# Joined stage of a graph network kernel: the gate's halves copied raw, one Silu over both, and both Silu of the convolution behind it

## The chip, the cores and the metric

One Trainium2 chip, one of its cores. The metric is the device time of one execution in microseconds; of several runs the median is given. TensorE (PE) multiplies matrices, VectorE (DVE) does elementwise work and scans, ScalarE (ACT) evaluates functions, GpSimd (POOL) issues the gathers, SyncE (SP) issues most other transfers. Engines run their own instructions in order and wait for each other by semaphores.

## The reference, cut to what matters

The input x (6250 nodes, 256 features) is normalised, goes through a graph layer and a mixing layer, is added up, and then goes through a layer of 8 experts. The graph layer has two branches that don't depend on each other: attention over 100,000 edges, and a selective scan over the nodes sorted by their degree. The change is in the scan branch:

```
xz = xs @ in_proj_w.T
xc, z = jnp.split(xz, 2, axis=-1)
xp = jnp.pad(xc, ((K - 1, 0), (0, 0)))
xc = sum((xp[k:k + n] * conv_w[:, k] for k in range(K))) + conv_b
xc = jax.nn.silu(xc)
...
y = y + xc * D_param
y = y * jax.nn.silu(z)
return y @ out_proj_w.T
```

## The kernel before, in words

Four stages run one after the other: `stage_project`, `stage_both`, `stage_mix` and `stage_experts`. `stage_both` is the joined stage: it runs the scan branch and the edge branch together, on the same engines.

Nodes are padded to 6272 and cut into 14 chunks of 448. For each chunk the scan branch goes through 16 states, one per step (`s`, 0 to 15), and each of these 224 steps also handles one group ("quad") of 4 x 128 edges. Features lie on 128 partitions in two halves, so a chunk's tile is 128x896 and one half is 128x448. The order of work is written out by hand in the four functions named `chunk`, one for each of TensorE, ScalarE, VectorE and GpSimd (SyncE has one too). What is done in a step s of chunk g:

- VectorE (`chunk`, L1348): adds scores for the quad of the next step (`score_sum`, L1306), weighs the gathered rows of this step's quad (`weigh`, L1335, which waits for `exponential`), then `leaky`, `drives` (L1270), `logits` for the next quad (L1322), two scans (L1278), adds to the sums of a tile (`gather_up`, L1343, which waits for TensorE's `sum_rows`), `read_out` (L1286). In steps 6 and 7 it does the convolution of the next chunk, one half each (L1241, L1244); in 14 and 15 it makes dt and u of the next chunk.
- ScalarE (`chunk`, L1090): `decays` of the next step (L1025, two Exp), `distance` (L1050), `exponential` (L1073, one Exp for the next quad), `weigh_last` (L1084), `one_hot` (L1057), `save` (L1029, waits for both scans of this step), `bring` (L1066, copies TensorE's work bank to `g_sel`). Then, in some steps, a piece of the next chunk's preparation: in 5 and 6 `conv_in`, **in 7 and 8 `gate` (L983) and `conv_out` (L989), one half each**, in 9 `split_high` (L995, L998), in 10 and 11 `dt_in`, then the logarithm up to step 13.
- TensorE (`chunk`, L897): `sum_rows` (L890), `target_scores` (L853), `turn_one_hot` (L867, into the one PSUM work bank `m_work_ps`), `spread_b` (L814), `add` of the step before (L829, into `y_ps`), then a wait for `bring`, then the preparation that shares the work bank: in steps 5 to 8 `in_proj` (L795), in 9 `x_proj` (L803, needs both halves of the convolution's output), in 10 and 11 `dt_proj` (L809); last `spread_c` (L818).
- GpSimd (`chunk`, L736): gathers the rows of a quad four ahead (L746), after TensorE has summed the quad that held the buffer (`settle`, L66), and at its step 14 splits the next chunk's projection (`split_low`, L727 to L733).

The work bank is handed to and fro: `in_proj` of step 8 (z, second half) waits for `bring` and for the first `gate` to have read the bank, and `gate` waits for `in_proj`. ScalarE holds one set of function tables at a time; Exp, Silu and Ln need a load of theirs where another set is in, and Copy, Identity and Abs come without a load of their own. These loads (ACT_TABLE_LOAD) are put in by the compiler, and the profile gives them the line of the instruction that follows.

Chunks 1 to 13 are prepared inside the steps of the chunk before; chunk 0 is prepared ahead of the loop (L1133 to L1147).

Of the kernel before, what the change touches and what calls it, by code (L numbers as in the profile page):

```python
# [18 lines left out]
ACT = mybir.ActivationFunctionType  # L19
# [5 lines left out]
H2 = D // P  # L25
# [4 lines left out]
CH = TT * TILES  # L30
# [9 lines left out]
START = 1  # L40
# [5 lines left out]
def sb(nc, ctx, name, shape, dt=F32):  # L46
    return ctx.enter_context(nc.sbuf_tensor(name, shape, dt))


def ps(nc, ctx, name, shape, dt=F32):  # L50
    return ctx.enter_context(nc.psum_tensor(name, shape, dt))


def sems(nc, ctx, stage, names):

    made = [nc.alloc_semaphore(name=f"{stage}_{n}") for n in names.split()]
    for sem, n in zip(made, names.split()):
        if n.rstrip("0123456789") not in FROM_ZERO:
            nc.sync.sem_inc(sem, START)  # L59
    return made  # L60
# [454 lines left out]
def stage_both(nc, a, t):  # L515
    with ExitStack() as ctx:
        def two(name, shape, dt=F32):
            return [sb(nc, ctx, f"m_{name}{c}", shape, dt) for c in range(2)]
# [24 lines left out]
        zs, xc, dt = two("zs", [P, H2, CH]), two("xc", [P, H2, CH]), two("dt", [P, H2, CH])  # L543
# [18 lines left out]
        first = sb(nc, ctx, "g_first", [NT, 4])  # L562
# [36 lines left out]
        work_ps = ps(nc, ctx, "m_work_ps", [P, 512])  # L599
# [3 lines left out]
        st_ps = ps(nc, ctx, "g_st_ps", [P, 512])  # L603
        acc_ps = ps(nc, ctx, "g_acc_ps", [P, PAIRS, 512])

        (w_ok, pick_in, pick_ok, aexp_ok, aneg_ok, state0, rows_in, xs_mm, xs_ok, xz_mm, xz_ok, kept, keep_ok, tap, z_ok, xc_ok, dbc_mm,
         dbc_ok, rest_ok, parts_ok, dt_mm, pre_ok, nabs_ok, ex_ok, ex1_ok, lg_ok, resid, sum_ok, dt_ok, u_ok, skip_ok, yg_ok,
         yrow_mm, yrow_ok, y_out) = sems(
            nc, ctx, "m", "w_ok pick_in pick_ok aexp_ok aneg_ok state0 rows_in xs_mm xs_ok xz_mm xz_ok kept keep_ok tap z_ok xc_ok "
            "dbc_mm dbc_ok rest_ok parts_ok dt_mm pre_ok nabs_ok ex_ok ex1_ok lg_ok resid sum_ok dt_ok u_ok skip_ok yg_ok "  # L610
            "yrow_mm yrow_ok y_out")
        b_mm, c_mm, decay_ok, drive_ok, scanned, hc_ok, hc_used, saved = sems(
# [20 lines left out]
        def there(g, s):  # L633

            return not isinstance(g, int) or 0 <= g * STATES + s < QUADS
# [322 lines left out]
        def _(act):  # L958
# [20 lines left out]
            def gate(g, c, m, ahead=True):  # L979
                act.wait_ge(xz_mm, START + 4 * g + m + 3)  # L980
                if ahead:
                    act.wait_ge(yg_ok, START + g - 1)
                nc.scalar.activation(zs[c][:, m, :], work_ps[:, 0:CH], ACT.Silu).then_inc(z_ok, 1)  # L983

            def conv_out(g, c, k, ahead=True):
                act.wait_ge(tap, START + 8 * g + 4 * k + 4)
                if ahead:
                    act.wait_ge(yg_ok, START + g - 1)
                nc.scalar.activation(xc[c][:, k, :], conv[:, k, :], ACT.Silu, bias=vecs[:, k, TAPS:TAPS + 1]).then_inc(xc_ok, 1)  # L989
# [29 lines left out]
            def decays(g, c, s):  # L1019
                if s == 0:  # L1020
                    act.wait_ge(dt_ok, START + g + 1)
                if there(g, s - 2):
                    act.wait_ge(scanned, START + 2 * quad_no(g, s - 2) + 2)
                for k in range(H2):
                    nc.scalar.activation(decay[s % 2][:, k, :], dt[c][:, k, :], ACT.Exp, scale=a_neg[:, k, s:s + 1]).then_inc(decay_ok, 1)  # L1025

            def save(g, s):
                act.wait_ge(scanned, START + 2 * quad_no(g, s) + 2)
                nc.scalar.activation(state[:, :, s:s + 1], h_t[:, :, CH - 1:CH], ACT.Copy).then_inc(saved, 1)  # L1029
# [7 lines left out]
            def one_hot_waits(g, s):  # L1037
                if there(g, s):
                    act.wait_ge(target_in[s % 2], START + 16 * PAIRS * (g * (STATES // 2) + s // 2 + 1))
                    if there(g, s - 2):  # L1040
                        act.wait_ge(selT_ok, START + quad_no(g, s - 2) + 1)
                        act.wait_ge(st_mm, START + quad_no(g, s - 2) + 1)
                        act.wait_ge(turn_mm, START + quad_no(g, s - 2) + 1)

            def distance(g, s):
                if not there(g, s):
                    return
                for b in range(PAIRS):
                    cols = slice(b * PAIR * P, (b + 1) * PAIR * P)
                    nc.scalar.activation(away[:, s % 2, cols], target[:, s % 2, cols], ACT.Abs,  # L1050
                                         bias=slot_minus[:, bass.ds(quad_no(g, s) * PAIRS + b, 1)]).then_inc(away_ok, 1)

            def one_hot(g, s):
                if not there(g, s):
                    return
                act.wait_ge(away_ok, START + PAIRS * (quad_no(g, s) + 1))
                nc.scalar.activation(selT[:, s % 2, :], away[:, s % 2, :], ACT.Relu, scale=-1.0, bias=ones[:, 0:1]).then_inc(selT_ok, 1)  # L1057
# [10 lines left out]
            def exponential(g, s):  # L1068
                if not there(g, s):
                    return  # L1070
                q, n = slot_use(g, s)
                act.wait_ge(logit_ok, START + quad_no(g, s) + 1)
                nc.scalar.activation(got[:, q, :, D:D + HEADS], logit[:, q].rearrange("p (m h) -> p m h", m=QUAD), ACT.Exp,  # L1073
                                     bias=shift[:]).then_inc(exp_ok, 1)

            def weigh_last(g, s):

                if not there(g, s):
                    return
                q, n = slot_use(g, s)  # L1080
                act.wait_ge(exp_ok, START + quad_no(g, s) + 1)
                for h in range(HEADS):
                    feats = got[:, q, BY_DVE, h * FO:(h + 1) * FO]
                    last = nc.scalar.activation(feats, feats, ACT.Identity, scale=got[:, q, BY_DVE, D + h:D + h + 1])  # L1084
                last.then_inc(weighed_act, 1)

            def after(g, s):
                return (g, s) if s < STATES else (g + 1, s - STATES)

            def chunk(g, c, first, final):  # L1090
                for s in range(STATES):
                    if there(*after(g, s + 3)):
                        one_hot_waits(*after(g, s + 3))
                    if s + 1 < STATES:
                        decays(g, c, s + 1)
                    elif not final:
                        decays(g + 1, 1 - c, 0)
                    distance(*after(g, s + 3))
                    exponential(*after(g, s + 1))
                    weigh_last(*after(g, s + 1))  # L1100
                    one_hot(*after(g, s + 3))
                    save(g, s)
                    bring(*after(g, s + 2))
                    if s in (1, 2) and not first:
                        out_row(g - 1, s - 1)
                    if not final:
                        if s in (3, 4):
                            turned(g + 1, s - 3)
                        if s == 5:
                            carry(g + 1)  # L1110
                        if s in (5, 6):
                            conv_in(g + 1, s - 5)
                        if s in (7, 8):
                            gate(g + 1, 1 - c, s - 7, not first)
                            conv_out(g + 1, 1 - c, s - 7, not first)
                        if s == 9:
                            split_high(g + 1, 1 - c, not first)
                        if s in (10, 11):
                            dt_in(g + 1, s - 10)
                        if s == 11:  # L1120
                            exp_dt(g + 1)
                        if s == 12:
                            one_dt(g + 1)
                        if s == 13:
                            log_dt(g + 1)
# [11 lines left out]
                conv_in(0, m)  # L1137
            for m in range(2):
                gate(0, 0, m, False)
                conv_out(0, 0, m, False)  # L1140
            split_high(0, 0, False)
            for k in range(H2):
                dt_in(0, k)
# [21 lines left out]
        def _(dve):  # L1165
# [122 lines left out]
            def gated(g, c):  # L1288
                dve.wait_ge(hc_used, START + STATES * (g + 1))
                dve.wait_ge(yg_ok, START + g)  # L1290
                dve.wait_ge(yrow_mm, START + 2 * g)
                dve.wait_ge(z_ok, START + 2 * g + 2)
                nc.vector.tensor_tensor(yg[:], y_ps[:, :, 0:CH], zs[c][:], ALU.mult).then_inc(yg_ok, 1)

            st = st_ps[:, 0:QUAD * CODE].rearrange("p (j c) -> p j c", c=CODE)
# [1302 lines left out]
```

## Time and profile before

| what | us |
|---|---|
| median of 3 runs | 4398.98 (4398.97 to 4408.35) |
| the profiled execution | 4402.53 |
| its span, first to last instruction | 4400.1 |
| stretch of the joined stage's 14 chunks | 752 to 2265 |
| busy over the span: TensorE, VectorE | 3398.0, 2918.2 |
| busy over the span: ScalarE, GpSimd | 2058.8, 1826.4 |

The profile is of one execution. Times in the rows are from the start of the span. A row of the timeline gives start, duration, engine, line, operation, output<-input, and in brackets the idle time of the engine just before and what ended it. "x4" means that many instructions merged into a row; their common duration is given. Rows of the groups give total busy time and the mean of one in ns.

### The profile page before, as it was taken

The numbers are of one execution on the slowest core, as the hardware profiler recorded it, in microseconds if no ns is written. First come the engines' busy times: TensorE is split into PE (matmuls) and PEld (weight loads), VectorE is DVE, ScalarE is ACT, GpSimd is POOL, SyncE is SP. The second block draws the span as 40 slices with busy tenths as digits, with TensorE's granted clock in tenths as the row PEclk, the third lists the DMA queues.
The fourth block names the chain that finished last, engine by engine and source line by source line (L and its number), as shares of the span: only waits on it lengthen the run. The fifth ranks groups of instructions, "written<-read, shape, count | busy, mean of one in ns | idle before, by whom it ended". The sixth has DMA issues, their size and how long they took to land. (4 is left out here: it accounts for less than half of the span.)

```text
span 4400.1 us, 77111 instructions
## 1 busy us (share of the span) xinstructions
PE 3398.0 (77%) x17592; PEld 2285.8 (52%) x17593; DVE 2918.2 (66%) x5843; ACT 2058.8 (47%) x4324; POOL 1826.4 (42%) x2018
## 2 busy tenths in 40 slices
PE   7887303777887888777873588888888289999998
PEld 5666202555555555555542355555555156666666
DVE  5666833999999999999985576666666233333333
ACT  3332614788878877777872122232322023333333
POOL 0000044777776767677772243443433112222222
PEclk8888555999999999999997789898989589999999
DMA  2221213444444544444576112121220432222221
GB/s 66 63 67 55 90 59 87 119 123 122 121 126 121 124 118 122 118 121 121 126 112 154 45 38 63 38 67 48 53 59 26 157 107 32 33 33 34 34 32 28
DMA packets 383506, 358.70 MB, mean 82 GB/s; under 512 B 169267, under 2 KB 342965, under 8 KB 382948
## 3 DMA queue, kind: packets, MB, share of 16 engines
q1 hardware_dynamic: 297524, 178.07, 16.1%
q0 software_dynamic: 68944, 161.55, 15.5%
q10 hardware_dynamic: 16704, 15.45, 1.3%
q8 instruction: 111, 1.82, 0.2%
q14 instruction: 223, 1.83, 0.1%
HBM read 281.34 MB, written 73.61 MB: 81 GB/s over the span
## 5 line engine op out<-in xcount | busy, mean ns | idle before, releaser
L746 POOL DMA_INDIRECT g_got<-t_table,g_idx x896 | 1007.4, 1124 | 266.9 <-issue 246.5
L890 PE MATMUL g_acc_ps<-g_got,g_sel 128*128 128x260 f32 x1792 | 476.1, 412 | 181.8 <-DVE g_got L1335 135.3
L1278 DVE TENSOR_TENSOR_SCAN m_h<-m_decay,m_state,m_drive 128x448 f32<-128x448 f32 x448 | 502.7, 1163 | 10.4 <-issue 3.5
L890 PEld LDWEIGHTS g_acc_ps<-g_got,g_sel 128*128 128x128 f32 x1792 | 355.7, 203 | 295.1 <-issue 224.6
L2361 PE MATMUL e_h_ps<-e_w,e_xT 128*128 x848 | 401.8, 597 | 29.8 <-SPq L2311 29.8
L2384 PE MATMUL e_y_ps<-e_w,e_hT 128*128 x1696 | 383.8, 379 | 0.8 <-DVE e_y L2502 0.8
L829 PE MATMUL m_y_ps<-m_hc,m_ident 128*128 128x448 f32 x896 | 381.7, 548 | 1.0 <-DVE m_hc L1286 1.0
L2384 PEld LDWEIGHTS e_y_ps<-e_w,e_hT 128*128 128x128 f32 x1696 | 314.0, 190 | 39.7 <-issue 1.4
L199 POOL DMA_INDIRECT t_xs<-r_xrows,r_rank_i x49 | 47.7, 974 | 604.4 <-DVE r_rank_i L489 589.8
L1025 ACT ACTIVATE m_decay<-m_dt,m_a_neg 128x448 f32<-128x448 f32 x448 | 273.3, 659 | 48.2 <-DMA g_target<-in_targets 16.2
L2331 POOL COPY e_at<-e_who 128x1 int32 (+1 forms) x106 | 19.2, 181 | 666.4 <-ACT e_wy L2434 661.8
L2502 DVE TENSOR_TENSOR e_y<-e_y_ps,e_b 128x256 f32<-128x256 f32 x106 | 45.0, 424 | 318.6 <-PE e_y_ps L2384 318.6
L1270 DVE TENSOR_TENSOR m_drive<-m_u,m_b_ps 128x896 f32<-128x896 f32 x224 | 241.6, 1078 | 6.8 <-issue 6.8
L1286 DVE TENSOR_TENSOR m_hc<-m_h,m_c_ps 128x896 f32<-128x896 f32 x224 | 241.7, 1079 | 0.4
L1084 ACT ACTIVATE g_got<-g_got 128x64 f32<-128x64 f32 x896 | 238.4, 336 | 7.3
L2492 DVE TENSOR_TENSOR e_h<-e_h_ps,e_b 128x512 f32<-128x512 f32 x212 | 142.0, 689 | 137.7 <-issue 80.9
L1335 DVE TENSOR_TENSOR g_got<-g_got 128x768 f32<-128x768 f32 x224 | 213.4, 953 | 29.2 <-ACT g_got L1073 28.4
L829 PEld LDWEIGHTS m_y_ps<-m_hc,m_ident 128*128 128x128 f32 x896 | 176.0, 197 | 96.4 <-issue 93.2
L2361 PEld LDWEIGHTS e_h_ps<-e_w,e_xT 128*128 128x128 f32 x848 | 145.8, 192 | 133.8 <-issue 133.6
L2416 ACT ACTIVATE e_h<-e_h 128x512 f32<-128x512 f32 x212 | 132.8, 626 | 175.2 <-DVE e_h L2492 175.2
L1050 ACT ACTIVATE g_away<-g_target,g_slot_minus 128x256 bf16<-128x256 int32 x448 | 200.3, 495 | 0.8 <-DMA g_target<-in_targets 0.8
L1343 DVE TENSOR_TENSOR g_agg<-g_agg,g_acc_ps 128x260 f32 x448 | 184.6, 412 | 16.7 <-PE g_acc_ps L890 15.4
(419 smaller groups left out, 7201.8 us busy)
## 6 DMA issues: line engine op xcount, KB each, us to landing
g_target<-in_targets SPq DMA_DIRECT2D x448, 128.0 KB
e_w<-in_ffn_W SPq DMA_DIRECT2D x16, 1024.0 KB, 10.8
g_got<-t_table,g_idx POOLq DMA_INDIRECT x896
e_rows<-t_xd ACTq DMA_DIRECT2D x106, 130.0 KB, 2.1
g_idx<-in_edges SPq DMA_DIRECT2D x448, 2.0 KB
t_table<-p_tab SPq DMA_DIRECT2D x14, 462.0 KB, 4.5
p_x<-in_xT SPq DMA_DIRECT2D x14, 448.0 KB, 5.2
t_xnT<-p_xn SPq DMA_DIRECT2D x14, 448.0 KB, 2.7
```

What stands on the lines that cost most here:

```text
L746: nc.gpsimd.indirect_dma_start(out=got[:, q, m, :], out_offset=None, in_=t["table"], in_offset=bass.IndirectOffsetOnAxis(ap=idx[:, q, m, 0 ...
L829: last = nc.tensor.matmul(y_ps[:, k, 0:CH], ident[:], hc[s % 2][:, k, :], start=(s == 0), stop=(s == STATES - 1))
L890: last = nc.tensor.matmul(acc_ps[:, b, 0:D + HEADS], sel[:, s % 2, b * PAIR + m, :], got[:, q, b * PAIR + m, 0:D + HEADS], start=(m == 0), ...
L1025: nc.scalar.activation(decay[s % 2][:, k, :], dt[c][:, k, :], ACT.Exp, scale=a_neg[:, k, s:s + 1]).then_inc(decay_ok, 1)
L1050: nc.scalar.activation(away[:, s % 2, cols], target[:, s % 2, cols], ACT.Abs, bias=slot_minus[:, bass.ds(quad_no(g, s) * PAIRS + b, 1)]).t ...
L1084: last = nc.scalar.activation(feats, feats, ACT.Identity, scale=got[:, q, BY_DVE, D + h:D + h + 1])
L1270: nc.vector.tensor_tensor(drive[:], u[:], over_halves(b_ps[:, 0:CH]), ALU.mult).then_inc(drive_ok, 1)
L1278: nc.vector.tensor_tensor_scan(h_t[:, k, :], decay[s % 2][:, k, :], drive[:, k, :], state[:, k, s:s + 1], ALU.mult, ALU.add).then_inc(scan ...
L1286: nc.vector.tensor_tensor(hc[s % 2][:], h_t[:], over_halves(c_ps[:, 0:CH]), ALU.mult).then_inc(hc_ok, 1)
L1335: nc.vector.tensor_tensor(feats, feats, got[:, q, 0:BY_DVE, D:D + HEADS].unsqueeze(3).to_broadcast([P, BY_DVE, HEADS, FO]), ALU.mult).then ...
L2361: last = nc.tensor.matmul(h_ps[:, 2 * q + n, :], xT[q][:, k, :], w1[:, e, k * HID + n * 512:k * HID + (n + 1) * 512].rearrange("p e n -> p ...
L2384: last = nc.tensor.matmul(y_ps[:, 0:D], hT[j % 2][:, c, :], w2[:, e, c * D:(c + 1) * D].rearrange("p e n -> p (e n)"), start=(c == 0), sto ...
```

## The change

Both `gate` calls copy their half of z from PSUM without a function. In step 8, after the second, a new `gate_silu` applies Silu in place to both halves at once and signals a new semaphore `zs_ok`, for which `gated` on VectorE now waits. Both halves of `conv_out` follow it in step 8; none is left in step 7. The preparation of chunk 0 is ordered the same way.

```
-                nc.scalar.activation(zs[c][:, m, :], work_ps[:, 0:CH], ACT.Silu).then_inc(z_ok, 1)
+                nc.scalar.activation(zs[c][:, m, :], work_ps[:, 0:CH], ACT.Copy).then_inc(z_ok, 1)
+
+            def gate_silu(g, c):
+                act.wait_ge(z_ok, START + 2 * g + 2)
+                nc.scalar.activation(zs[c][:], zs[c][:], ACT.Silu).then_inc(zs_ok, 1)
...
                         if s in (7, 8):
                             gate(g + 1, 1 - c, s - 7, not first)
-                            conv_out(g + 1, 1 - c, s - 7, not first)
+                        if s == 8:
+                            gate_silu(g + 1, 1 - c)
+                            for k in range(H2):
+                                conv_out(g + 1, 1 - c, k, not first)
...
             for m in range(2):
                 gate(0, 0, m, False)
-                conv_out(0, 0, m, False)
+            gate_silu(0, 0)
+            for k in range(H2):
+                conv_out(0, 0, k, False)
...
-                dve.wait_ge(z_ok, START + 2 * g + 2)
+                dve.wait_ge(zs_ok, START + g + 1)
```

## Rows read from the trace of the kernel before

**Rows 1.** Busy time of the stretch that the joined stage takes. Columns: stretch, its length, busy us by engine.

```profile
752.00:2265.00 1513.00, 1220.69 (x6994) 788.75 (x6992) 1421.37 (x2328) 1191.76 (x2876) 1082.27 (x1103) 0.96 0.49 121
```

**Rows 2.** Groups by line in 752 to 2265, ScalarE: busy and mean ns, then idle before.

```profile
L1025 ACT ACT_TABLE_LOAD x39 | 50.0, 1283 | 0.7
...
L983 ACT ACT_TABLE_LOAD x26 | 33.4, 1283 | 0.5
...
L983 ACT ACTIVATE m_zs<-m_work_ps 128x448 f32<-128x448 f32 x26 | 14.1, 543 | 16.0 <-PE m_work_ps L795 16.0
...
L1009 ACT ACTIVATE m_ex<-m_nabs 128x896 f32<-128x896 f32 x13 | 12.4, 951 | 0.4
```

**Rows 3.** Waits in 752 to 2265, VectorE: us in total, times, longest.

```profile
DVE g_got L1335 <- ACT g_got L1073: 24.8, 41, 1.2
DVE g_agg L1343 <- PE g_acc_ps L890: 15.4, 32, 0.9
```

**Rows 4.** Timeline of ScalarE, steps 7 and 8 of one chunk: start us, us, instruction.

```profile
1260.24 0.54 ACT L983 ACTIVATE m_zs<-m_work_ps 128x448 f32<-128x448 f32 x1 [0.56 <-PE m_work_ps L795]
...
1262.66 1.23 ACT L1025 ACTIVATE m_decay<-m_dt,m_a_neg 128x448 f32<-128x448 f32 x2
...
1264.59 0.29 ACT L1073 ACTIVATE g_got<-g_logit,g_shift 128x16 f32<-128x16 f32 x1
...
1266.59 0.57 ACT L1066 ACTIVATE g_sel<-m_work_ps 128x512 f32<-128x512 f32 x1
1267.18 1.28 ACT L983 ACT_TABLE_LOAD   x1
1269.03 0.54 ACT L983 ACTIVATE m_zs<-m_work_ps 128x448 f32<-128x448 f32 x1 [0.56 <-PE m_work_ps L795]
1269.46 0.66 ACT L989 ACTIVATE m_xc<-m_conv,m_vecs 128x448 f32<-128x448 f32 x1
...
1271.44 1.23 ACT L1025 ACTIVATE m_decay<-m_dt,m_a_neg 128x448 f32<-128x448 f32 x2
...
1273.37 0.29 ACT L1073 ACTIVATE g_got<-g_logit,g_shift 128x16 f32<-128x16 f32 x1
```

**Rows 5.** Timeline of VectorE, the same steps.

```profile
1262.62 0.17 DVE L1322 SCALAR_TENSOR_TENSOR g_logit<-g_st_ps,g_lr 128x16 f32<-128x16 f32 x1
1262.83 2.19 DVE L1278 TENSOR_TENSOR_SCAN m_h<-m_decay,m_state,m_drive 128x448 f32<-128x448 f32 x2
...
1266.67 0.95 DVE L1335 TENSOR_TENSOR g_got<-g_got 128x768 f32<-128x768 f32 x1
...
1272.66 0.16 DVE L1306 TENSOR_TENSOR g_z<-g_got,g_st_ps 128x16 f32<-128x16 f32 x1
1273.69 0.96 DVE L1335 TENSOR_TENSOR g_got<-g_got 128x768 f32<-128x768 f32 x1 [0.88 <-ACT g_got L1073]
```

**Rows 6.** Timeline of TensorE, steps 8 and 9 of that chunk.

```profile
1264.79 1.67 PE L829 MATMUL m_y_ps<-m_hc,m_ident 128*128 128x448 f32 x4
1267.22 1.77 PE L795 MATMUL m_work_ps<-m_xsT,m_w_in 128*128 128x448 f32 x4 [0.76 <-ACT g_sel L1066]
...
1276.00 1.76 PE L803 MATMUL m_work_ps<-m_xc,m_w_dbc 128*112 128x448 f32 x4 [1.33 <-ACT g_sel L1066]
...
1277.78 1.92 PE L890 MATMUL g_acc_ps<-g_got,g_sel 128*128 128x260 f32 x8
```

**Rows 7.** Timeline of GpSimd and VectorE, from step 10 to step 14 of that chunk.

```profile
1279.87 0.19 POOL L66 TENSOR_TENSOR g_token<-g_token 128x1 f32<-128x1 f32 x1 [3.14 <-PE g_acc_ps L890]
...
1289.09 1.02 POOL L727 TENSOR_TENSOR m_rest<-m_dbc,m_parts 32x448 f32<-32x448 f32 x1 [2.94 <-DMA g_got<-t_table,g_idx]
...
1302.36 0.17 DVE L1306 TENSOR_TENSOR g_z<-g_got,g_st_ps 128x16 f32<-128x16 f32 x1 [1.02 <-issue]
```

**Rows 8.** Timeline of ScalarE and GpSimd, before the first chunk.

```profile
722.72 0.54 ACT L995 ACTIVATE m_dbc<-m_work_ps 112x448 f32<-112x448 f32 x1 [1.91 <-PE m_work_ps L803]
...
747.36 1.02 POOL L727 TENSOR_TENSOR m_rest<-m_dbc,m_parts 32x448 f32<-32x448 f32 x1 [2.71 <-DMA g_got<-t_table,g_idx]
```

More of the change, by code:

```diff
@@ L604, in stage_both @@
         acc_ps = ps(nc, ctx, "g_acc_ps", [P, PAIRS, 512])
-        (w_ok, pick_in, pick_ok, aexp_ok, aneg_ok, state0, rows_in, xs_mm, xs_ok, xz_mm, xz_ok, kept, keep_ok, tap, z_ok, xc_ok, dbc_mm,
+        (w_ok, pick_in, pick_ok, aexp_ok, aneg_ok, state0, rows_in, xs_mm, xs_ok, xz_mm, xz_ok, kept, keep_ok, tap, z_ok, zs_ok, xc_ok, dbc_mm,
          dbc_ok, rest_ok, parts_ok, dt_mm, pre_ok, nabs_ok, ex_ok, ex1_ok, lg_ok, resid, sum_ok, dt_ok, u_ok, skip_ok, yg_ok,
          yrow_mm, yrow_ok, y_out) = sems(
-            nc, ctx, "m", "w_ok pick_in pick_ok aexp_ok aneg_ok state0 rows_in xs_mm xs_ok xz_mm xz_ok kept keep_ok tap z_ok xc_ok "
+            nc, ctx, "m", "w_ok pick_in pick_ok aexp_ok aneg_ok state0 rows_in xs_mm xs_ok xz_mm xz_ok kept keep_ok tap z_ok zs_ok xc_ok "
             "dbc_mm dbc_ok rest_ok parts_ok dt_mm pre_ok nabs_ok ex_ok ex1_ok lg_ok resid sum_ok dt_ok u_ok skip_ok yg_ok "
```

## The prediction

> **What bounds the kernel now.** I read four views in this order. First the busy time of the stretch from 752 to 2265 us, in which the joined stage runs its 14 chunks: VectorE is busy 1421 of 1513 us, ScalarE 1192, TensorE 1221 [rows 1]. VectorE is the bound, and whatever ScalarE saves counts only where VectorE or TensorE waits for it. Second, ScalarE's groups: 39 table loads before the decays (3 per prepared chunk, 13 chunks), 26 before the gate, each 1.283 us [rows 2]. Third, VectorE's waits: 24.8 us for the exponential on ScalarE, in 41 waits, about 1.9 us per prepared chunk, and 15.4 us for TensorE's sums [rows 3]. So ScalarE does reach the path, for a few microseconds per chunk. Fourth, the timelines of one chunk show where. The exponential that follows step 7's gate starts at 1264.59, 1.80 us after its input (1262.62 + 0.17), and is done at 1264.88; VectorE needs it at 1266.67 and does not wait [rows 4, 5]. After step 8's gate the exponential starts at 1273.37, ends at 1273.66, and VectorE, done with its score sum at 1272.82, starts weighing at 1273.69 after 0.88 us of idle time [rows 4, 5]. From there ScalarE is the late one: TensorE waits 1.33 us for its copy `bring` before x_proj and only then sums the rows of step 10 (1277.78) [rows 6]; GpSimd, waiting 3.14 us for that sum, starts the next gather at 1279.87, splits the parts at 1289.09, and VectorE waits 1.02 us for the gather behind that at 1302.36 [rows 7]. **The path crosses ScalarE at the end of step 8**, not in step 7.
>
> **Step 7, what is taken away.** Now: gate at 1260.24, then Silu of the convolution, a table load, decays at 1262.66 [rows 4]. After: a Copy (I take the 0.54 us of the Silu it replaces, same tile and source), then decays at once. Two activations on end start 0.43 apart (1269.03 to 1269.46), so decays start at about 1260.68: 1.98 us earlier. The Silu load ahead of the gate goes too, but is worth nothing: it ran while ScalarE waited for in_proj and ended 0.56 us before it, as in step 8 (1267.18 to 1268.46, gate at 1269.03) [rows 4]. VectorE did not wait here, so the 1.98 us is only a lead, and it has to be carried into step 8.
>
> **How much of the lead is carried.** The exponential cannot start before VectorE's logits end at 1262.79, so 1.80 us at most pass. `save` cannot start before the two scans end at 1265.02, so `bring` (1266.59) starts no earlier than about 1265.2 and ends near 1265.8. TensorE then has its own queue ahead of in_proj: the additions into y_ps run from 1264.79 to 1266.46 [rows 6]. So in_proj can move from 1267.22 to 1266.46 and no further: TensorE's idle time there, 0.76 us, is what the lead can win. Gate 1 starts 0.76 us earlier. I take 0.8, as matmuls overlap a little.
>
> **Step 8, what is added.** Now from the start of the gate to the decays: 1271.44 - 1269.03 = 2.41 us [rows 4]. After, in order on one engine: Copy 0.54 and gap 0.02; a table load for Silu 1.28 and gap 0.01, which nothing hides, because it comes behind the Copy that had to wait for in_proj; Silu over both halves, 128x896, for which the row with this shape has 0.951 [rows 2], less the 0.11 overlap, 0.84; Silu of the convolution half 0, 0.66 less 0.10, 0.56; half 1 with its gap 0.68; the load for Exp with its gaps 1.30. The sum is 5.23, so 2.82 us more. The new wait on z_ok is covered by the load in between: I take nothing for it, and its upper end is one overlap lost, 0.1. The wait on the second tap of half 1 costs nothing (those taps ended in step 7). TensorE's wait for z_ok gets the Copy in place of a Silu of the same length; x_proj, which needs xc_ok, stands at 1276.00, 4 us behind. VectorE's wait for zs_ok comes in the next chunk. No DMA and nothing on the queues of SP and GpSimd is moved.
>
> **Net.** 2.82 - 0.8 = 2.0 us later per chunk at the decays of step 9, just where VectorE already waits, so its 0.88 us becomes 2.9. Does anything behind absorb it? `bring`, x_proj and the sum of step 10 are on ScalarE's own chain and move by 2.0, and so does the GpSimd chain released by that sum, which is what VectorE waits for at 1302.36 [rows 6, 7]. Both chains shift alike, so I take nothing as absorbed. Thirteen chunks are prepared in the loop: 13 x 2.0 = 26 us. The first chunk's preparation gets about 2.8 us longer too, but is free: its projection is copied at 722.72 and its next user, GpSimd's split, starts at 747.36, held by a gather [rows 8]. If that cover were gone it would cost 2.8.
>
> The profiled execution took 4402.5 us, 3.5 above the median of the runs, 4399.0; with 26 us it would be 4428.5, and against the median I forecast **4425 us**. Bounds: nothing of the lead carried, 2.82 x 13 = 37, gives 4436; all of it carried, 2.82 - 1.98 = 0.84 each, gives 4410.
>
> A sentence on a page: the Trainium skill, "ScalarE: Activation LUTs", section "What ACT_TABLE_LOAD costs", gives about 1283 ns for the load and about 1380 ns of drain, 2.66 us per switch; here the load agrees, but from the end of the Silu (1270.12) to the decays (1271.44) there are 1.32 us in all, so no drain shows [rows 4]. By the page's figure, as an estimate, step 8 would add 4.2 and the sum would be about 13 x 3.4 = 44 us. The measurement decides.
>
> **Rivals.**
> (a) ScalarE's work in total decides: **faster**. The place is ScalarE's in-order queue over steps 7 to 9, where two loads go (2.57) and one 0.95 us Silu comes: 1.6 us less per chunk, 13 x 1.6 = 21, 4378 us. It decides only if the gate no longer waits for in_proj, that is if the idle time ahead of it (16.0 us in 26 gates [rows 2]) and the cover of the load are not tied to `bring`. For it: VectorE's 24.8 us of waits are for ScalarE. Against: in_proj starts right behind `bring` and takes 1.8 us, so the load was hidden each time [rows 4, 6]. Chance 0.08. The Trainium skill, same page, section "Rules for kernel authors", says to group functions by table set and do all of one set before switching; this change follows it, and that rule is this rival.
> (b) Roughly **no change**, in three forms: the whole lead is carried (+11 us); the Silu load is placed ahead of the second Copy and hides in the wait for in_proj (2.82 - 1.30 - 0.8 = 0.7 each, +9 us); or the chain through GpSimd keeps its time and its 1.02 us of wait absorbs half (+13 us). For the second: Copy might be served with either set loaded. Against: the load at 1267.18 stands directly ahead of the Silu that needs it, behind the Copy at 1266.59, not ahead of it [rows 4]. Against the third: the gather is released by the sum that is late. 4408 to 4412. Chance 0.17.
> (c) The forecast, slower by 15 to 37 us: 0.75.
>
> A difference of 0.3%, 13 us, is about what a measurement of this kernel tells from no change. Faster: (a), 0.08. Within: (b), 0.17. Slower: (c), 0.75. The range goes from 4407, which takes in (b), to 4437, the upper bound.
>
> **What would show it.** After the change I expect 13 loads before a Silu and 26 before the decays in the stretch; the joined Silu near 0.95 us; a load between the second gate Copy and the joined Silu with no idle time ahead; step 7's decays starting 0.44 us behind the Copy; VectorE's wait for the exponential at step 10 about 2.9 us in place of 0.88, and the total of that wait up from 24.8 to some 50 us; steps 8 and earlier of VectorE unchanged. I am wrong if the load hides ahead of the second Copy, if in_proj of step 8 starts over 1 us earlier against the logits of that step than now, or if VectorE's waits in steps 10 to 14 shrink as the one at step 10 grows.

## The result, and the profile after

The changed kernel takes 4442.3 us (median of 6 runs, 4437.6 to 4451.1) against 4399.0: 1.0097 of the time before, 95% interval 1.0081 to 1.0112, so 43 us more. The forecast was 4425, range 4407 to 4437: the sign was right, the size too small by 17 us, and the result lies 5 us above the upper end of the range.

The stretch of the joined stage, in the columns of [rows 1]. In both kernels it holds the 13 chunks in which a next chunk is prepared and the first steps of the last one, not all 14: the last chunk runs on to about 2357 us before and 2397 after. The 13 intervals between the first scan of one chunk and of the next take 1534.8 us in place of 1496.0, 38.9 more in these two profiled executions; ScalarE is busy 1172 us in place of 1192.

```profile
752.00:2305.00 1553.00, 1235.48 (x6998) 794.33 (x6997) 1417.27 (x2331) 1172.31 (x2864) 1083.03 (x1106) 0.96 0.49 118
```

ScalarE's groups [rows 2]: 13 loads fewer in either place, and the gates now wait 51.9 us for in_proj in place of 16.0, because no load fills that time.

```profile
L1029 ACT ACT_TABLE_LOAD x26 | 33.4, 1283 | 0.5
L987 ACT ACT_TABLE_LOAD x13 | 16.7, 1283 | 0.2
...
L983 ACT ACTIVATE m_zs<-m_work_ps 128x448 f32<-128x448 f32 x26 | 14.1, 544 | 51.9 <-PE m_work_ps L795 51.9
...
L987 ACT ACTIVATE m_zs<-m_zs 128x896 f32<-128x896 f32 x13 | 12.4, 951 | 0.1
```

VectorE's waits [rows 3]. The wait for the exponential went from 24.8 to 45.1 us, the wait for TensorE's sums from 15.4 to 34.8, and the wait ahead of the score sum, which reads gathered rows, from 25.9 (not among the rows shown) to 32.9; the profile names no engine for that one.

```profile
DVE g_got L1344 <- ACT g_got L1077: 45.1, 31, 2.9
DVE g_agg L1352 <- PE g_acc_ps L890: 34.8, 18, 3.4
DVE g_z L1315 <- issue: 32.9, 17, 4.3
```

ScalarE in steps 7 to 9 of the chunk of [rows 4]. After the Copy of step 7 the decays start at once. Behind the Copy of step 8 stand the load, the joined Silu, two Silu of the convolution and the load for Exp, 5.24 us from gate to decays; the forecast had 5.23.

```profile
1269.29 0.54 ACT L983 ACTIVATE m_zs<-m_work_ps 128x448 f32<-128x448 f32 x1 [1.86 <-PE m_work_ps L795]
1269.73 1.22 ACT L1029 ACTIVATE m_decay<-m_dt,m_a_neg 128x448 f32<-128x448 f32 x2
...
1277.17 0.54 ACT L983 ACTIVATE m_zs<-m_work_ps 128x448 f32<-128x448 f32 x1 [2.37 <-PE m_work_ps L795]
1277.73 1.28 ACT L987 ACT_TABLE_LOAD   x1
1279.03 0.95 ACT L987 ACTIVATE m_zs<-m_zs 128x896 f32<-128x896 f32 x1
1279.88 1.21 ACT L993 ACTIVATE m_xc<-m_conv,m_vecs 128x448 f32<-128x448 f32 x2
1281.11 1.28 ACT L1029 ACT_TABLE_LOAD   x1
1282.41 1.23 ACT L1029 ACTIVATE m_decay<-m_dt,m_a_neg 128x448 f32<-128x448 f32 x2
...
1284.34 0.29 ACT L1077 ACTIVATE g_got<-g_logit,g_shift 128x16 f32<-128x16 f32 x1
```

VectorE in step 10 [rows 5]: it waits 2.86 us for the exponential in place of 0.88, as forecast (2.9), and then 2.50 us for TensorE's sums, which was not.

```profile
1281.64 0.16 DVE L1315 TENSOR_TENSOR g_z<-g_got,g_st_ps 128x16 f32<-128x16 f32 x1
1284.66 0.96 DVE L1344 TENSOR_TENSOR g_got<-g_got 128x768 f32<-128x768 f32 x1 [2.86 <-ACT g_got L1077]
...
1291.63 0.42 DVE L1352 TENSOR_TENSOR g_agg<-g_agg,g_acc_ps 128x260 f32 x1 [2.50 <-PE g_acc_ps L890]
```

TensorE in steps 8 to 10 [rows 6], in_proj first. Before x_proj it has nothing to do for 3.95 us (1.33 before), and then x_proj takes 2.87 us in place of 1.76 and the sums of step 10 2.35 in place of 1.92. The same instructions run slower.

```profile
1275.47 1.67 PE L795 MATMUL m_work_ps<-m_xsT,m_w_in 128*128 128x448 f32 x4
...
1286.96 2.87 PE L803 MATMUL m_work_ps<-m_xc,m_w_dbc 128*112 128x448 f32 x4 [3.95 <-ACT g_sel L1070]
...
1290.00 2.35 PE L890 MATMUL g_acc_ps<-g_got,g_sel 128*128 128x260 f32 x8
```

The granted clock goes with it, and an experiment below shows that it is the cause. The rows are the 5 us from the start of x_proj, first in the kernel before, in two of its 13 chunks, then in the kernel after. The columns are stretch, length, busy us (count) of TensorE, its weight loads, VectorE, ScalarE and GpSimd, then the granted clock.

```profile
1276.00:1281.00 5.00, 5.00 (x32) 3.43 (x33) 4.00 (x7) 3.08 (x7) 1.39 (x3) 1.00 0.36 96
2203.87:2208.87 5.00, 5.00 (x32) 3.44 (x33) 4.01 (x7) 3.07 (x7) 1.38 (x3) 1.00 0.35 92
```

```profile
1286.94:1291.94 5.00, 4.98 (x12) 2.97 (x13) 2.50 (x4) 1.94 (x4) 0.00 (x0) 0.66 0.23 46
2238.99:2243.99 5.00, 4.98 (x12) 3.08 (x13) 2.51 (x4) 2.20 (x5) 0.00 (x0) 0.66 0.26 53
```

In all 13 chunks of the kernel before this stretch has a clock of 1.00, 2.4 GHz. In all 13 of the changed kernel it is 0.50 to 0.67: TensorE falls to 1.2 GHz for 3.4 us or more there. This is the second part of the cost. The kernel before has stretches at half clock too, 24 begun in its 13 chunks, but 23 of them in steps 13 to 0 and none in steps 9 to 12; the changed kernel has 34, and 13 of them are these new ones.

### The profile page after: what moved, and what is told of

Its sections match the earlier page's. It is cut to its first block and busy times, and to the rows that moved or that the text cites. A ratio compares the mean times of both kernels' runs of the same rounds, so it can differ in the third digit from the quotient of the medians.

```text
span 4441.6 us, 77100 instructions
## 1 busy us (share of the span) xinstructions
PE 3410.1 (77%) x17592; PEld 2287.2 (51%) x17593; DVE 2913.2 (66%) x5843; ACT 2039.7 (46%) x4312; POOL 1825.3 (41%) x2018
```

## The experiments

The theory after the result: per chunk the change makes ScalarE 1.5 to 1.9 us later at the end of step 8, and TensorE, with 4 us without work, loses its clock and 1.0 to 1.4 us more. Rivals: the loads or the joined Silu cost something of their own; the clock only goes along with the delay; step 7 does not matter. Each kernel was timed beside the kernel before on the same chip. The lengths of steps below are means over the 13 chunks of one profiled execution, from the first scan of one step to that of the next, so VectorE's wait for the exponential just ahead of the scans of step 10 counts in step 9. The half clock is counted where a stretch begins in steps 9 to 11.

| kernel | us (runs) | ratio to before, 95% | 13 chunks, us | steps 9, 10, 11, 12 | chunks with a half-clock stretch begun in steps 9 to 11 |
|---|---|---|---|---|---|
| before | 4399.0 (6) | 1 | 1496.0 | 7.14 7.33 6.98 7.41 | 0 |
| after | 4442.3 (6) | 1.0097 (1.0081 to 1.0112) | 1534.8 | 8.69 8.83 6.49 7.67 | 13 |
| small Silu ahead | 4416.5 (6) | 1.0047 (1.0027 to 1.0067) | 1506.9 | 7.39 7.85 6.55 7.59 | 5 |
| TensorE filled | 4435.5 (4) | 1.0076 (1.0056 to 1.0097) | 1526.4 | 8.66 7.33 6.79 7.54 | 0 |
| both | 4411.2 (8) | 1.0030 (1.0018 to 1.0042) | 1502.1 | 7.38 7.33 6.98 7.41 | 0 |
| ScalarE made late | 4453.2 (4) | 1.0120 (1.0092 to 1.0149) | 1550.4 | 9.09 8.98 6.60 7.59 | 13 |
| convolution moved only | 4409.6 (10) | 1.0022 (1.0009 to 1.0035) | 1501.4 | 7.17 7.55 6.80 7.42 | 3 |
| convolution's half back | 4477.5 (4) | 1.0168 (1.0135 to 1.0201) | 1581.1 | 11.06 8.25 6.48 7.77 | 11 |
| before, filled | 4393.3 (10) | 1.0002 (0.9993 to 1.0011) | 1498.8 | 7.18 7.33 6.98 7.41 | 0 |
| Silu in the wait | 4389.7 (10) | 0.9981 (0.9971 to 0.9992) | 1483.5 | 6.16 7.33 6.98 7.41 | 0 |
| joined Silu in step 14 | 4391.7 (10) | 0.9989 (0.9979 to 0.9999) | 1481.5 | 5.99 6.97 6.98 7.42 | 0 |
| joined Silu with the log | 4384.6 (11) | 0.9982 (0.9972 to 0.9991) | 1474.9 | 6.00 6.96 6.98 7.41 | 0 |

The row "before" belongs to the row "after". The later kernels were timed in three groups, and the kernel before had a median of 4397.0 us in the first (small Silu ahead, TensorE filled, convolution moved only, Silu in the wait), 4396.4 in the second (both, ScalarE made late, convolution's half back, joined Silu in step 14) and 4393.4 in the third (before filled, joined Silu with the log).

### A small Silu ahead of the second gate

```
+                        if s == 8:
+                            nc.scalar.activation(ahead_t[:], ones[:, 0:1], ACT.Silu)
                         if s in (7, 8):
                             gate(g + 1, 1 - c, s - 7, not first)
```

> The changed kernel with one Silu of 128x1 elements on ScalarE ahead of the second gate's Copy in step 8, so that the table load for Silu can run while ScalarE waits for in_proj. Theory (serial work of 1.9 us per chunk on ScalarE, plus 1.0 us per chunk because TensorE's clock is halved after 4 us without work): the load (1.28 us) and the small Silu (0.2 us) fit into the 2.4 us from the end of bring to the gate, so 13 x 1.30 = 17 us are won, 4425 us; if TensorE's shorter idle time (3.95 less 1.3) also keeps the clock up, another 13, 4412 us. Rival (the load was not what the change exposed): 4442 us, no change against the changed kernel.

Measured 4416.5 us, between the two figures. ScalarE's timeline at the end of step 8, in this kernel's chunk 4:

```profile
1268.16 1.28 ACT L1119 ACT_TABLE_LOAD   x1
1269.46 0.20 ACT L1119 ACTIVATE m_ahead_t<-g_ones 128x1 f32<-128x1 f32 x1
1270.48 0.54 ACT L984 ACTIVATE m_zs<-m_work_ps 128x448 f32<-128x448 f32 x1 [0.82 <-PE m_work_ps L796]
...
1274.44 0.67 ACT L1030 ACTIVATE m_decay<-m_dt,m_a_neg 128x448 f32<-128x448 f32 x1
```

The load and the small Silu end at 1269.66, 0.82 us before the gate, and from gate to decays there are 3.96 us in place of 5.24. Step 9 falls from 8.69 to 7.39, by the 1.30 of the load. TensorE's idle time before x_proj falls to between 2.1 and 2.7 us, and the half clock stays in 5 of 13 chunks. So the exposed load is 1.30 us in each of 13 chunks, 17 us of the 43, and the rival (not the load) is out. Against its own kernel before it is 19.5 us slower, where the changed kernel was 43 slower; the part of the 24 us beyond the load comes with the clock that stays up in the other 8 chunks (step 10 is 7.85, not 8.83).

### TensorE filled while it waits

```
+                    if s == 9 and not final:
+                        for b in range(PAIRS):
+                            pe.wait_ge(acc_ok[b], START + quad_no(g, s) + 1)
+                        for n in range(7):
+                            nc.tensor.matmul(acc_ps[:, n % 2, 264:512], ident[:], w_in[:, 0, 0:248], start=True, stop=True)
```

> The changed kernel with 7 matmuls of 128x248 f32 more on TensorE in step 9 (about 3.1 us of work into unused columns of the sums' banks), in the time in which it waits for bring. They compute nothing that is used. Theory (clock): the half-clock stretch of 3.41 us at step 10 is gone in all 13 chunks, x_proj and the sums of step 10 take 1.0 us less, about 13 us in all, 4429 us. Rival (the 1.0 us per chunk comes from ScalarE's order, the clock only goes along with it): 4442 us or more, step 10 as long as in the changed kernel.

TensorE in steps 9 and 10 of one chunk, and the 5 us from the start of x_proj there:

```profile
1284.03 3.09 PE L914 MATMUL g_acc_ps<-m_w_in,m_ident 128*128 128x248 f32 x14
1288.09 1.76 PE L803 MATMUL m_work_ps<-m_xc,m_w_dbc 128*112 128x448 f32 x4 [0.97 <-ACT g_sel L1075]
...
1289.88 1.92 PE L890 MATMUL g_acc_ps<-g_got,g_sel 128*128 128x260 f32 x8
```

```profile
1288.00:1293.00 5.00, 4.91 (x32) 3.44 (x33) 4.10 (x7) 3.02 (x8) 0.56 (x2) 1.00 0.23 57
```

With 3.09 us of matmuls that nothing uses, x_proj is back at 1.76 us and the sums at 1.92, at a clock of 1.00, and so it is in all 13 chunks; step 10 is 7.33, as in the kernel before. ScalarE is as late as before the filling (step 9 at 8.66). Steps 9 to 12 together take 1.36 us less than in the changed kernel: 31.68 less 30.32. That is 18 us in 13 chunks, but steps outside these took some back (the 13 chunks are 8.5 us shorter), and the time came out at 4435.5, 6.7 less where 13 were expected. The intervals of this kernel and of the changed one overlap (1.0056 to 1.0097, 1.0081 to 1.0112), so the gain in the whole time is not shown. What is shown, in every chunk of the profiled execution, is that step 10 gets its length back when the clock stays up while ScalarE is just as late; the rival (ScalarE's order, with the clock only going along) is out.

### Both remedies

The small Silu as above and 5 matmuls in step 9.

> The changed kernel with both remedies: the small Silu ahead of the second gate, and 5 unused matmuls of 128x248 (about 2.2 us) on TensorE in step 9. The small Silu alone left 5 half-clock stretches at step 10 in 13 chunks, at step lengths of 7.85 us in the mean against 7.33 in the kernel before. Theory (clock): none is left, step 10 is at 7.35 in the mean, 0.5 x 13 = 6.5 us less than with the small Silu alone, 4410 us. Rival: 4416 us as with the small Silu alone.

4411.2 us as expected (4410), and steps 10 to 12 are those of the kernel before to 0.01 us. Step 9 keeps 0.24 us. Against its own kernel before 14.8 us are left of the 43, so the two remedies together take away 28. Of the 14.8 step 9 explains 3 and step 13 (7.42 against 7.05) 5; the rest is open.

### The filling alone, as a control

The kernel before with the same lines and 2 matmuls.

> The kernel before with 2 unused matmuls of 128x248 (0.9 us) on TensorE in step 9, inside the 1.34 us in which it waits for bring. It is the control for the filled kernels: they must not win or lose by the filling itself. Theory: the kernel before has no half-clock stretch at step 10, so nothing is won: 4397 us, step 10 at 7.33. Rival (filling helps in another way than by the clock): under 4390 us.

1.0002 with an interval of 0.0009 either way: filling wins nothing where the clock is up.

### ScalarE made late with plain work

```
                             conv_out(g + 1, 1 - c, s - 7, not first)
+                        if s == 8:
+                            for n in range(4):
+                                nc.scalar.activation(late_t[:, n, :], w_in[:, 0, 0:CH], ACT.Copy)
```

> The kernel before with nothing of the change, but four Copies of 128x448 f32 more on ScalarE at the end of step 8, behind the second Silu of the convolution. They start about 0.44 us apart, so the decays of step 9 come 1.8 us later; no table load is added or moved. Theory (being late at the end of step 8 is what costs, whatever makes ScalarE late): 13 x 1.8 = 23 us if TensorE's clock stays up, 36 us if its idle time in step 9 (1.34 + 1.8 = 3.1 us) brings the half-clock stretch too: 4420 to 4433 us. Rival (the cost is bound to the table loads or to the joined Silu): within 4397 to 4405 us.

ScalarE at the end of step 8, then VectorE's wait and TensorE's x_proj in the same chunk:

```profile
1280.65 0.54 ACT L984 ACTIVATE m_zs<-m_work_ps 128x448 f32<-128x448 f32 x1 [0.56 <-PE m_work_ps L796]
...
1281.65 1.97 ACT L1119 ACTIVATE m_late_t<-m_w_in 128x448 f32<-128x448 f32 x4
...
1284.92 1.23 ACT L1026 ACTIVATE m_decay<-m_dt,m_a_neg 128x448 f32<-128x448 f32 x2
```

```profile
1287.17 0.98 DVE L1339 TENSOR_TENSOR g_got<-g_got 128x768 f32<-128x768 f32 x1 [2.92 <-ACT g_got L1074]
```

```profile
1289.47 3.23 PE L804 MATMUL m_work_ps<-m_xc,m_w_dbc 128*112 128x448 f32 x4 [3.19 <-ACT g_sel L1067]
```

Four plain Copies, no load moved, and the picture of the changed kernel is there: 2.92 us of wait for the exponential, x_proj at 3.23 us after 3.19 us of idle time, a half clock in 13 of 13 chunks. From the gate (1280.65) to the decays there are 4.27 us, 1.86 more than in the kernel before, as expected of ScalarE, but the kernel is 57 us slower than its own kernel before, and its 4453.2 us lie outside the 4420 to 4433 that were expected. Most of it lies where expected, though it is more than the 36 us expected there (steps 9 to 12: 3.4 us per chunk more than before, 44 us), the rest in steps whose share changes from kernel to kernel. The rival, that the cost is bound to loads or to the joined Silu, is out.

### The convolution's Silu moved, nothing else

```
-                            conv_out(g + 1, 1 - c, s - 7, not first)
+                        if s == 8:
+                            for k in range(H2):
+                                conv_out(g + 1, 1 - c, k, not first)
```

> The kernel before with one part of the change: both Silu of the convolution in step 8, the gates as before with Silu from PSUM. Step 7 loses 0.68 us of ScalarE's work, all of it carried into step 8 since it is under 0.76; step 8 gets 0.56. Theory: 13 x (0.56 - 0.68) = -2, so 4397 us, no change from before. Rival (a lead from step 7 is not carried): 13 x 0.56 = +7, 4406 us.

4409.6 us, a miss of 13, and over the rival's 4406 too. Step 9 is as before (7.17 against 7.14), which is the theory's even balance and speaks against the rival, by which it would be 0.56 longer. Step 10 is 0.22 longer: TensorE's idle time before x_proj grew from 1.34 to 1.89 us in most chunks, and in 3 of them the half clock appeared; step 11 is 0.18 shorter, so that steps 9 to 12 together cost 1 us. The 13 chunks are 5.4 us longer, nearly all of it in step 13 (7.48 against 7.05), and the profiled execution, at 4399.2 us, was the fastest of the ten. So most of the 12.6 us by which the median is over the 4397.0 of its own kernel before is seen in no trace and stays open.

### One part undone: the convolution's first Silu back in step 7

```
+                        if s == 7:
+                            conv_out(g + 1, 1 - c, 0, not first)
                         if s == 8:
                             gate_silu(g + 1, 1 - c)
-                            for k in range(H2):
-                                conv_out(g + 1, 1 - c, k, not first)
+                            conv_out(g + 1, 1 - c, 1, not first)
```

> The changed kernel with one part undone: the convolution's first Silu back in step 7, behind the raw Copy. There it needs a load that nothing hides and the load for Exp: ScalarE's decays of step 8 start 1.4 us later than in the kernel before (3.4 later than in the changed one), step 8 loses 0.56 us. Theory: the lead from step 7, 0.9 us, turns into a lag of 1.4 us, so 2.3 - 0.56 = 1.7 us more per chunk than the changed kernel, 13 x 1.7 = 22, 4464 us. Rival (nothing of step 7 reaches step 8): 13 x 0.56 = 7 us less than the changed kernel, 4435 us.

ScalarE at the end of step 7:

```profile
1276.47 0.54 ACT L983 ACTIVATE m_zs<-m_work_ps 128x448 f32<-128x448 f32 x1 [1.86 <-PE m_work_ps L795]
1277.04 1.28 ACT L993 ACT_TABLE_LOAD   x1
1278.33 0.67 ACT L993 ACTIVATE m_xc<-m_conv,m_vecs 128x448 f32<-128x448 f32 x1
...
1280.31 1.23 ACT L1029 ACTIVATE m_decay<-m_dt,m_a_neg 128x448 f32<-128x448 f32 x2
```

4477.5 us, 35 over the changed kernel where 22 were expected. From gate to decays there are 3.84 us where the changed kernel has 0.44. Of these 3.40 us 2.9 arrive at the second gate (in the mean 7.97 us behind the first scan of step 8, against 5.03); less the 0.56 of the Silu that is gone, the decays of step 9 come 2.4 later, and step 9 is 11.06 us, 2.37 longer. What ScalarE is early or late in step 7 does reach step 8; the rival is out. With raw gates, a Silu left alone in step 7 brings two loads with it.

The clock in this kernel is a warning against reading too much from TensorE's idle time. In four of the 13 chunks it was idle for 3.1 to 3.6 us before x_proj, and its clock stayed at 1.00 behind that. One of them, with the 5 us from the start of x_proj:

```profile
1295.91 1.76 PE L803 MATMUL m_work_ps<-m_xc,m_w_dbc 128*112 128x448 f32 x4 [3.60 <-ACT g_sel L1070]
```

```profile
1295.91:1300.91 5.00, 5.00 (x32) 3.44 (x33) 4.01 (x7) 3.07 (x7) 0.65 (x2) 1.00 0.20 49
```

In two of the four a half-clock stretch had begun early in step 9 and was over by then; in the other two there was none.

### The same work in the time in which ScalarE waits

The second gate with Silu straight from PSUM, behind the other three:

```
+                            if s == 8:
+                                for k in range(H2):
+                                    conv_out(g + 1, 1 - c, k, not first)
+                                gate_silu(g + 1, 1 - c)
                             gate(g + 1, 1 - c, s - 7, not first)
-                        if s == 8:
-                            gate_silu(g + 1, 1 - c)
-                            for k in range(H2):
-                                conv_out(g + 1, 1 - c, k, not first)
```

In this kernel `gate_silu` works on the first half of z alone.

> The changed kernel with step 8 in another order: both Silu of the convolution and the Silu of z's first half in place come ahead of the second gate, which takes Silu straight from PSUM; in step 7 still only the raw Copy. The load for Silu and most of the three Silu run while ScalarE waits for in_proj. Theory: from the end of bring, load 1.28, then 0.56 + 0.56 + 0.45 + gate 0.54, load for Exp 1.30, so the decays of step 9 start 0.96 us earlier than in the kernel before: 13 x 0.96 = 12 us less than before, 4386 us, and no half-clock stretch at step 10. Rival (VectorE's waits in steps 9 to 13 are not set by ScalarE at the end of step 8): 4399 us as before.

```profile
1255.72 1.28 ACT L993 ACT_TABLE_LOAD   x1
1257.02 1.23 ACT L993 ACTIVATE m_xc<-m_conv,m_vecs 128x448 f32<-128x448 f32 x2
1258.15 0.56 ACT L987 ACTIVATE m_zs<-m_zs 128x448 f32<-128x448 f32 x1
1258.62 0.52 ACT L983 ACTIVATE m_zs<-m_work_ps 128x448 f32<-128x448 f32 x1
...
1260.45 1.23 ACT L1029 ACTIVATE m_decay<-m_dt,m_a_neg 128x448 f32<-128x448 f32 x2
```

4389.7 us, 0.9981 (0.9971 to 0.9992). The chain runs without a gap from the load for Silu to the decays, 4.73 us, and step 9 is 6.16, 1.0 less than before. The forecast was 4386, the rival 4399. Here the idea of the change, one load per chunk for all Silu, pays 7 us against its own kernel before, because the load stands where ScalarE waited anyway.

### The joined Silu later

Both gates raw, the convolution's Silu ahead of the second gate, and the joined Silu at the end of step 14, or behind the logarithm in step 13:

```
                         if s == 13:
                             log_dt(g + 1)
+                            gate_silu(g + 1, 1 - c)
```

> The changed kernel with both Silu of the convolution ahead of the second gate's raw Copy in step 8, and the joined Silu over z at the end of step 14, where VectorE makes dt for 3.3 us and ScalarE waits for it. From the end of bring in step 8: load 1.28, Silu 0.56 + 0.56, Copy 0.54, load for Exp 1.30, so the decays of step 9 start about 1.4 us earlier than in the kernel before. Theory: 13 x 1.4 = 18 us less than before if VectorE's waits in steps 9 to 13 shrink by that much, 4379 us; step 14 gets two loads and 0.95 us (3.5 us on ScalarE), hidden behind dt. Rival (step 14 has no such room, or the gather sets the end of steps 10 to 14): 4390 us or more, with steps 14, 15 or 0 longer than 9.55, 7.0 and 7.2 us.

> The changed kernel with both Silu of the convolution ahead of the second gate's raw Copy in step 8, and the joined Silu right behind the logarithm in step 13, before the load for Exp that stands there anyway: one table load less than with the joined Silu in step 14. ScalarE gets 1.28 + 0.95 = 2.2 us more in step 13, and the exponential behind it ended 3.3 us before VectorE needed it. Theory: as the kernel with the joined Silu in step 14, stage 14 us shorter than before, and without its longer step 15 (8.45 us in the mean against 8.12): 4383 us. Rival (ScalarE's lateness in step 13 reaches VectorE): 4397 us or more, step 14 longer than 9.55 us.

The first gave 4391.7 us, where 4379 were expected. Step 9 is at 5.99 and step 10 at 6.97, together 1.5 us per chunk less than before, about the 1.4 that were expected. That would be 20 us, but the 13 chunks are only 14.5 us shorter in the profile: other steps take back 5, step 15 most of it (8.45 against 8.12). The median of the runs is only 5 us under that of its own kernel before, so the whole time is the rival's (4390 or more); the difference between 14.5 and 5 is open. The second gave **4384.6 us, 0.9982 of the kernel before (0.9972 to 0.9991)**: faster than both kernels compared here, by 9 us against its own kernel before, where the forecast of 4383 had meant 14. Step 15 is at 8.19 and step 14 as before, so ScalarE's longer step 13 does not reach VectorE. ScalarE in its step 13 in a chunk, and VectorE's waits in its stretch (745 to 2240):

```profile
1293.20 1.28 ACT L1021 ACT_TABLE_LOAD   x1
1294.50 0.95 ACT L1021 ACTIVATE m_lg<-m_ex 128x896 f32<-128x896 f32 x1
1295.46 1.28 ACT L987 ACT_TABLE_LOAD   x1
1296.76 0.95 ACT L987 ACTIVATE m_zs<-m_zs 128x896 f32<-128x896 f32 x1
...
1299.02 1.23 ACT L1029 ACTIVATE m_decay<-m_dt,m_a_neg 128x448 f32<-128x448 f32 x2
```

```profile
DVE g_agg L1352 <- PE g_acc_ps L890: 11.4, 37, 0.6
DVE g_got L1344 <- ACT g_got L1077: 11.3, 28, 0.8
```

The wait for the exponential is down from 24.8 to 11.3 us [rows 3]. The two late forms of the change and the one with Silu in the wait can't be told apart by their intervals.

## Why the prediction was wrong

**What bounds the kernel, and where.** Right. The cost lies in steps 9 and 10 (8.69 and 8.83 us against 7.14 and 7.33); VectorE's steps 7 and 8 are unchanged (8.79 and 5.99 against 8.78 and 5.99).

**Step 7.** Right: the Copy takes 0.54, the decays follow 0.44 behind, the load ahead of the first gate was worth nothing, and the gates' idle time took its place.

**Step 8, the sum of what is added.** Right to 0.01 us: 5.24 measured, 2.83 more than before.

**How much of the lead is carried.** This term had the right mechanism and the wrong size. In_proj is held by TensorE's own additions, as I had it: in all 13 chunks of the changed kernel it starts 1.5 us behind the start of the additions, with no idle time between. But I took 0.8 us from one chunk. There it was 0.81, and the gate came 0.9 earlier. In every other chunk the sums of step 8 start 0.36 us earlier against the scan, so the additions start 0.3 to 0.6 us earlier too and in_proj can move further. The chunk ahead of the one read, before and after:

```profile
1154.94 1.77 PE L795 MATMUL m_work_ps<-m_xsT,m_w_in 128*128 128x448 f32 x4 [1.14 <-ACT g_sel L1066]
```

```profile
1159.73 1.69 PE L795 MATMUL m_work_ps<-m_xsT,m_w_in 128*128 128x448 f32 x4
```

In the kernel before in_proj starts 4.39 us behind the first scan of step 8 (1150.55), in the changed one 3.04 behind (1156.69): 1.35 us carried. In the mean of 13 chunks the gate comes 1.27 us earlier against that scan (5.03 behind it, not 6.30), so ScalarE is 2.83 - 1.27 = 1.56 us late, 20 us in all, not 26. Step 9 shows the same: 8.69 - 7.14 = 1.55. One of the prediction's own signs of being wrong, in_proj over 1 us earlier against the logits of step 8, came true in 10 of the 13 chunks; in the chunk read it was 0.80.

**"Both chains shift alike".** This is the step that failed, and it made the miss. I moved TensorE's work by ScalarE's delay and kept its duration; a change of its clock was put at nothing without a reason, and the upper bound of the range, 4436, had no room for it either. But a later bring also means more idle time for TensorE (1.33 to 3.95 us in the chunk read), and its granted clock, 1.00 in that place before, fell to half in 13 of 13 chunks. In the chunk read x_proj and the sums of step 10 took 1.54 us longer, and in the mean step 10 went from 7.33 to 8.83. Steps 10 to 12 together cost 1.27 us more per chunk, 17 us (step 11 gives 0.49 back); filling TensorE took this away and left step 9 as it was.

**The sum.** Steps 9 to 12 cost 1.55 + 1.27 = 2.8 us, 37 us of the 43. The forecast's 26 us came as near as it did because its two errors have opposite signs: 6 us too much for ScalarE's delay, and nothing for the clock's 17. Of the rest, in the profiled executions, step 13 takes 8 us more (7.67 against 7.05 in the mean, through two or three long waits ahead of the score sum), the other steps 6 less, and 4 come behind the 13 chunks. Step 13 is longest in the kernels that are late in step 9 (7.41 to 8.64), but it is 7.48 with the convolution moved only, which is not late there, and 7.32 in the kernel before with the filling; this share stays open.

**What was to cost nothing.** The first chunk's longer preparation was free: its first scan is at 751.30 us, at 753.03 before. VectorE's total wait for the exponential came to 45.1 us where some 50 were expected.

**The Trainium skill's figures.** The load of 1283 ns of "ScalarE: Activation LUTs", section "What ACT_TABLE_LOAD costs", was seen in every row; its drain of 1380 ns was not: from the end of the last Silu to the decays there are 1.32 us. The estimate by that drain, 44 us, comes near the measured 43, by accident: the experiment with the small Silu took 1.30 from step 9, not 2.66.

**Rivals.** (a), ScalarE's work in total: its busy time did fall, by 19.5 us (the rival had 21), and the time rose by 43. (b): the load was put behind the second Copy, directly ahead of its Silu. The kernel that puts it ahead with a small Silu shows about what this form would have given: 19.5 us more than before, not the rival's 9. Its two other forms are out as well. Of the lead of 1.98 us, 1.27 were carried. And no wait further on absorbs the delay: with TensorE filled, so that the clock stays up, step 9 keeps its 1.5 us, steps 10 to 12 take 21.66 us against 21.72 before, and step 13 is longer. What (a) claimed came true only where the load was also moved into the wait.

## What to carry to other kernels

Fewer table loads are worth something only if those that remain stand where the engine waits: here the two hidden Silu loads of a chunk became one in the open, and ScalarE did 20 us less work while the kernel took 43 us more. When an edit makes another engine's idle time longer, read that engine's granted clock in the stretch behind and price its next instructions at the lower level too. And look at more than one pass of a loop before taking a lead or a gap from it, since here every other chunk differed by 0.4 us.

## What the runs showed of the hardware

TensorE's clock behind its idle time before x_proj: with 1.34 us without work it was 1.00 in 13 of 13 chunks; with 1.6 to 1.9, half in 3 of 13; with 2.1 to 2.7, half in 5 of 13; with 3.2, and with 3.4 to 4.0, half in all 13. The idle time is not all that decides: with the convolution's half back it was 2.3 to 3.6 us (most of them 3.6), and the clock was half in 9 chunks and 1.00 in 4. In the changed kernel four matmuls of x_proj took 2.60 to 3.33 us in place of 1.76. Whether the product is used did not matter: 3.09 us of unused matmuls in the idle time held the clock at 1.00 in 13 of 13 chunks.

ScalarE's table load does not wait for what its function waits for. Directly ahead of a gate that had to wait for in_proj it ran in that wait and cost nothing; behind the Copy that waited, the same 1.28 us stood in the open, and taking them out of there won 1.30 us of step 9.
